# A cross-feature tower: four of layer 1's seven groups in high and low parts, and VectorE's accumulator with two columns of each field side by side

### Which function is being tuned?

```python
# e: (1024, 40, 16), gathered from 40 tables by ids; k0: (128, 40, 40); k1, k2: (128, 128, 40)
def _L0_rec_ref(x0, k0, k1, k2):
    x, outputs = x0, []
    for k in (k0, k1, k2):
        x = jnp.einsum('bhd,bmd,ohm->bod', x, x0, k)
        outputs.append(jnp.sum(x, axis=-1))
    return jnp.concatenate(outputs, axis=1)
z = _L0_rec_ref(e, k0, k1, k2)                     # (1024, 384)
h = jnp.concatenate([z, dense_ctx], axis=1)        # 16 more columns
h = jnp.maximum(h @ W_top1 + b_top1, 0.0)          # 512
h = jnp.maximum(h @ W_top2 + b_top2, 0.0)          # 256
y = h @ W_top3                                     # (1024, 1)
```

### Which lines change?

Groups 5 and 6 of layer 1 are taken in high and low parts as groups 0 and 1 were, from quad 5 on; for that the pairs are cut as 2, 2, 1, 2 groups and three of them stand at other slots, ScalarE and VectorE make a second `rows_high` and `rows_low` in each quad, and the weights' low parts `k0l` take the place of `k0s`. `sums` and `acc`, so far halves of one tensor, become two; `acc` holds, for each two columns of the output, the two values of field 0, of field 1, and so on, so that the four terms of a column lie 8 bytes apart (512 before). In the first five blocks, where GpSimd's sums are not the accumulator's seed, `merge` adds them to `acc` first and then reduces four terms, where it reduced eight.

```diff
@@ -47,12 +47,17 @@
 FIRST = GROUPS
 ROWS = M + M // 2
 HALF_ROWS = M + M // 2 + M // 10
-PAIRS = ((0, 2), (2, 4), (4, 6), (6, 7))
+PAIRS = ((0, 2), (2, 4), (4, 5), (5, 7))
+PAIR_OF = [i for i, (first, end) in enumerate(PAIRS) for g in range(first, end)]
 HALF_PARTS = (0, 2, 4, 7)
-SPLIT_FROM, SPLIT_GROUPS = 5, PAIRS[0][1]
+SPLIT_FROM, SPLIT_PAIRS = 5, (PAIRS[0], PAIRS[3])
+SPLIT_PLACE = {g: k for k, g in enumerate(g for first, end in SPLIT_PAIRS for g in range(first, end))}
+SPLIT_GROUPS = len(SPLIT_PLACE)
+K0_LOWS_AT = {(4 * SPLIT_FROM - 6, 9): 0, (4 * SPLIT_FROM - 4, 1): 1}
 NA = [5] * BLOCKS
@@ -104,8 +109,8 @@
 GATHERS_AT = [min((QUADS - 2) * EACH, 3 + int(_t * EACH / JB) + min(int(_t / 2), EACH - 3)) for _t in _times]
-FRONT = {"first": (-17,), "pair": (-14, -1, 2, 5), "layer1": (1, 3, 5, 7, 8, 10, 11), "scalars": (17,),
-         "ec": (17,), "x1_high": (12,), "x1_low": (13,), "z1": (14,), "rows_high": (-9,), "rows_low": (-6,)}
+FRONT = {"first": (-17,), "pair": (-14, -2, 1, 3), "layer1": (1, 3, 5, 7, 8, 10, 11), "scalars": (17,),
+         "ec": (17,), "x1_high": (12,), "x1_low": (13,), "z1": (14,), "rows_high": (-9, 5), "rows_low": (-6, 7)}
 FRONT_OF_2 = {"first": (1,), "pair": (3, 6, 9, 11), "layer1": (9, 11, 13, 15, 17, 19, 20), "scalars": (4,),
               "ec": (5,), "x1_high": (21,), "x1_low": (22,), "z1": (23,)}
 FRONT_OF_3 = {"first": (-8,), "pair": (-6, -2, 2, 6), "layer1": (1, 3, 5, 7, 8, 10, 11), "scalars": (-3,),
@@ -198,10 +203,11 @@
         rotated_odd, rotated_late = shared("rotated1", [P, GROUPS + 1, QC])
         rotated = [rotated_even, rotated_odd]
         rows_low = [late_low, rotated_late]
-        rows_high = sb("rows_high", [GP, SPLIT_GROUPS, QC], F32R)
-        k0s = sb("k0s", [GP, GROUPS, P])
+        rows_high = sb("rows_high", [GP, max(end - first for first, end in SPLIT_PAIRS), QC], F32R)
+        k0s, k0l = shared("k0s", [GP, GROUPS, P])
         k0h = sb("k0h", [GP, SPLIT_GROUPS, P], F32R)
-        k0l = sb("k0l", [GP, SPLIT_GROUPS, P], F32R)
         x1h = [sb(f"x1h{i}", [P, QC], F32R) for i in range(2)]
         x1l = [sb(f"x1l{i}", [P, QC], F32R) for i in range(2)]
         ec = [sb(f"ec{i}", [P, JB, M]) for i in range(4)]
@@ -211,9 +217,9 @@
         scaled = sb("scaled", [P, RING, QC])
         k0b = scaled[0:GP, 0:2, :].rearrange("p a b -> p (a b)")[:, 0:GROUPS * P]\
             .rearrange("p (g o) -> p g o", g=GROUPS)
-        partial = sb("partial", [P, 2, 2 * MC, P])
-        acc = partial[:, :, 0:MC, :]
-        sums = partial[:, :, MC:2 * MC, :].rearrange("p a k o -> p a (k o)")
+        sums = sb("sums", [P, 2, QC])
+        acc = sb("acc", [P, 2, P // 2, MC, 2])
         x2 = [sb(f"x2{i}", [P, P]) for i in range(2 * GB)]
         mask = sb("mask", [P, BB])
         ebd = [sb(f"ebd{i}", [P, JB, BB, M1]) for i in range(2)]
...
@@ -551,22 +558,26 @@
             def layer1(v, g):
                 n, at, cols = UNITS[v]
-                pe.wait_ge(pair_ready, len(PAIRS) * v + g // 2 + 1)
+                pe.wait_ge(pair_ready, len(PAIRS) * v + PAIR_OF[g] + 1)
                 if g == 0 and v:
                     pe.wait_ge(z1_out, v)
                     grams = grams_before(place("layer1", 0, v))
                     if grams:
                         pe.wait_ge(upper_out, grams)
-                if n >= SPLIT_FROM and g < SPLIT_GROUPS:
-                    pe.wait_ge(k0l_ready, 1)
-                    pe.wait_ge(rows_low_ready, n - SPLIT_FROM + 1)
-                    nc.tensor.matmul(x1_ps[:], k0h[:, g, :], rows_high[:, g, :], start=(g == 0), stop=False)
-                    nc.tensor.matmul(x1_ps[:], k0l[:, g, :], rows_high[:, g, :], start=False, stop=False)
-                    nc.tensor.matmul(x1_ps[:], k0h[:, g, :], rows_low[n % 2][0:GP, g, :], start=False, stop=False)\
+                start, stop = g == 0, g == GROUPS - 1
+                if n >= SPLIT_FROM and g in SPLIT_PLACE:
+                    k = SPLIT_PLACE[g]
+                    i = 0 if g < SPLIT_PAIRS[0][1] else 1
+                    pe.wait_ge(k0l_ready, i + 1)
+                    pe.wait_ge(rows_low_ready, len(SPLIT_PAIRS) * (n - SPLIT_FROM) + i + 1)
+                    high = rows_high[:, g - SPLIT_PAIRS[i][0], :]
+                    nc.tensor.matmul(x1_ps[:], k0h[:, k, :], high, start=start, stop=False)
+                    nc.tensor.matmul(x1_ps[:], k0l[:, g, :], high, start=False, stop=False)
+                    nc.tensor.matmul(x1_ps[:], k0h[:, k, :], rows_low[n % 2][0:GP, g, :], start=False, stop=stop)\
                         .then_inc(l1_step, 1)
                     return
                 nc.tensor.matmul(x1_ps[:, at:at + cols], k0s[:, g, :], rotated[n % 2][0:GP, g, at:at + cols],
-                                 start=(g == 0), stop=(g == GROUPS - 1)).then_inc(l1_step, 1)
+                                 start=start, stop=stop).then_inc(l1_step, 1)
             def layer2(kind, b, c, met=set()):
                 n, j, v = b // JB, b % JB, UNIT_OF_BLOCK[b]
@@ -714,11 +725,13 @@
                     act.wait_ge(ec_ready, 1 + sum(place("ec", 0, w) < here for w in range(1, len(UNITS))))
                 nc.scalar.copy(f_ps[0:GP, 0:cols], rotated[n % 2][0:GP, FIRST, at:at + cols]).then_inc(first_copied, 1)
-            def take_rows(v):
-                n, at, cols = UNITS[v]
-                act.wait_ge(pair_ready, len(PAIRS) * v + 1)
-                act.wait_ge(l1_step, GROUPS * (v - 1) + SPLIT_GROUPS)
-                nc.scalar.copy(rows_high[:], rotated[n % 2][0:GP, 0:SPLIT_GROUPS, :]).then_inc(rows_high_ready, 1)
+            def take_rows(v, i):
+                n, at, cols = UNITS[v]
+                first, end = SPLIT_PAIRS[i]
+                act.wait_ge(pair_ready, len(PAIRS) * v + PAIRS.index(SPLIT_PAIRS[i]) + 1)
+                act.wait_ge(l1_step, GROUPS * v + (SPLIT_PAIRS[0][1] if i else 0))
+                nc.scalar.copy(rows_high[:, 0:end - first, :], rotated[n % 2][0:GP, first:end, :]).then_inc(rows_high_ready, 1)
             def take_scalars(v):
                 n, at, cols = UNITS[v]
@@ -825,10 +838,12 @@
                         elif name == "x1_high":
                             take_x1(v)
                         elif name == "rows_high":
-                            take_rows(v)
+                            take_rows(v, i)
                     if (b, u) == (4, 0):
                         act.wait_ge(k0_ready, 1)
-                        nc.scalar.copy(k0h[:], k0s[:, 0:SPLIT_GROUPS, :]).then_inc(k0h_ready, 1)
+                        for first, end in SPLIT_PAIRS:
+                            last = nc.scalar.copy(k0h[:, SPLIT_PLACE[first]:SPLIT_PLACE[end - 1] + 1, :], k0s[:, first:end, :])
+                        last.then_inc(k0h_ready, 1)
                     if (b, u) in HIGHS_AT:
                         split(HIGHS_AT[b, u])
             def take_layer(done):
@@ -883,11 +898,13 @@
                 nc.vector.tensor_tensor(x1l[n % 2][:, at:at + cols], x1_ps[:, at:at + cols],
                                         x1h[n % 2][:, at:at + cols].bitcast(F32), ALU.subtract).then_inc(x1l_ready, 1)
-            def take_rows(v):
-                n, at, cols = UNITS[v]
-                dve.wait_ge(rows_high_ready, n - SPLIT_FROM + 1)
-                nc.vector.tensor_tensor(rows_low[n % 2][0:GP, 0:SPLIT_GROUPS, :], rotated[n % 2][0:GP, 0:SPLIT_GROUPS, :],
-                                        rows_high[:].bitcast(F32), ALU.subtract).then_inc(rows_low_ready, 1)
+            def take_rows(v, i):
+                n, at, cols = UNITS[v]
+                first, end = SPLIT_PAIRS[i]
+                dve.wait_ge(rows_high_ready, len(SPLIT_PAIRS) * (n - SPLIT_FROM) + i + 1)
+                nc.vector.tensor_tensor(rows_low[n % 2][0:GP, first:end, :], rotated[n % 2][0:GP, first:end, :],
+                                        rows_high[:, 0:end - first, :].bitcast(F32),
+                                        ALU.subtract).then_inc(rows_low_ready, 1)
             def take_z1(v):
                 n, at, cols = UNITS[v]
@@ -906,16 +923,17 @@
                         dve.wait_ge(x2_ready, b - 1)
                 for k in range(MC):
                     m = (NA[b] + c) * MC + k
-                    into = acc[:, b % 2, k, :]
+                    into = acc[:, b % 2, :, k, :]
+                    made = y_dve[i % YD][:, k * P:(k + 1) * P].rearrange("p (o r) -> p o r", r=2)
                     if c == 0 and b < LATE_SUMS:
-                        nc.vector.tensor_scalar(into, y_dve[i % YD][:, k * P:(k + 1) * P], ec[n % 4][:, j, m:m + 1], None,
+                        nc.vector.tensor_scalar(into, made, ec[n % 4][:, j, m:m + 1], None,
                                                 ALU.mult).then_inc(acc_step, 1)
                         continue
                     if c:
                         dve.wait_ge(acc_step, MC * (i - 1) + k + 1)
-                    nc.vector.scalar_tensor_tensor(out=into, in0=y_dve[i % YD][:, k * P:(k + 1) * P],
```

(27 more changed lines are left out.)

### Where does the old version spend its time?

One profiled execution on the slowest core, in us unless ns is written; L12 is line 12 of the kernel. 1 busy time (PEld: TensorE's weight loads), 2 busy tenths in 40 slices (PEclk: granted clock), 3 DMA queues, 4 the chain that ended last, 5 costly groups with the idle time before them and its releaser, 6 DMA issues.

```text
span 1266.5 us, 20890 instructions
## 1 busy us (share of the span) xinstructions
PE 1233.1 (97%) x5536; PEld 947.1 (75%) x5536; DVE 1051.1 (83%) x2970; ACT 884.7 (70%) x2837; POOL 994.6 (79%) x843
## 2 busy tenths in 40 slices
PE   2999999999999999999999999999999999999999
PEld 1776777777778777777777777777778877787777
DVE  4898899898875989989984898999896689878973
ACT  4665777777755777777873778777774777758872
POOL 7878898888975889988884898888886688856640
PEclk9999999999999999999999999999999999999999
DMA  6423632233330333332222332222333023332000
GB/s 175 101 63 85 154 68 59 68 73 72 72 72 3 72 72 72 72 72 68 53 51 47 71 68 56 48 60 63 70 72 72 15 63 68 72 70 55 4 1 1
DMA packets 130303, 81.37 MB, mean 64 GB/s; under 512 B 91255, under 2 KB 98935, under 8 KB 130056
## 3 DMA queue, kind: packets, MB, share of 16 engines
q1 hardware_dynamic: 119794, 77.27, 25.6%
q0 software_dynamic: 10240, 2.64, 2.8%
q10 hardware_dynamic: 150, 0.12, 0.0%
HBM read 73.42 MB, written 3.94 MB: 61 GB/s over the span
## 4 chain that ended last, share of the span: by engine, by line
PE 87%; POOL 4%; DVE 4%; issue 2%; DMA 2%; ACT 1%; SPq 0%; POOLq 0%; DVEq 0%; ACTq 0%
PE y_dve L589 11%; PE y_act L589 10%; PE y_dve L590 10%; PE y_dve L591 10%; PE y_act L590 10%; PE y_act L591 10%; PE x_ps L568 10%; PE g_ps L633 6%; DVE partial L916 2%; POOL partial L519 2%; POOL e L479 2%; PE g_ps L619 2%; PE f_ps L619 1%; DVE x L928 1%; PE x_ps L564 1%
## 5 line engine op out<-in xcount | busy, mean ns | idle before, releaser
L750 ACT ACTIVATE scaled<-y_act,ec 128x128 f32<-128x128 f32 x2556 | 725.7, 386 | 312.0 <-PE y_act L591 311.3
L916 DVE SCALAR_TENSOR_TENSOR partial<-y_dve,ec,partial 128x128 f32<-128x128 f32 x2544 | 696.4, 341 | 169.2 <-PE y_dve L591 128.6
L519 POOL TENSOR_TENSOR partial<-partial,scaled 128x512 f32<-128x512 f32 x383 | 517.5, 1351 | 85.0 <-ACT scaled L750 57.4
L479 POOL DMA_INDIRECT e<-in_table,ids_all x320 | 306.2, 957 | 58.1 <-issue 24.1
L589 PE MATMUL y_dve<-k1h,x1h 128*128 128x512 f32 x641 | 295.9, 462 | 3.0 <-DVE partial L916 1.8
L589 PE MATMUL y_act<-k1h,x1h 128*128 128x512 f32 x639 | 281.8, 441 | 1.8 <-issue 1.2
L590 PE MATMUL y_dve<-k1l,x1h 128*128 128x512 f32 x641 | 250.7, 391 | 0.0
L591 PE MATMUL y_dve<-k1h,x1l 128*128 128x512 f32 x641 | 250.0, 390 | 0.0
L590 PE MATMUL y_act<-k1l,x1h 128*128 128x512 f32 x639 | 249.8, 391 | 0.0
L591 PE MATMUL y_act<-k1h,x1l 128*128 128x512 f32 x639 | 249.1, 390 | 0.0
L519 POOL TENSOR_TENSOR partial<-scaled 128x512 f32<-128x512 f32 x128 | 166.9, 1304 | 82.4 <-ACT scaled L750 74.5
(11 more groups left out here) (142 smaller groups left out, 779.4 us busy)
## 6 DMA issues: line engine op xcount, KB each, us to landing
rotated<-e_rows SPq DMA_DIRECT2D x93, 560.0 KB
rotated<-e_rows SPq DMA_DIRECT2D x93, 80.0 KB
e<-in_table,ids_all POOLq DMA_INDIRECT x320, 6.2
ebd<-ec SPq DMA_DIRECT2D x256, 10.0 KB
G<-in_k_t SPq DMA_DIRECT2D x5, 512.0 KB, 5.6
k<-in_k_t SPq DMA_DIRECT2D x1, 2560.0 KB, 16.3
e_rows<-e SPq DMA_DIRECT2D x31, 80.0 KB, 2.4
e_rows<-e SPq DMA_DIRECT2D x31, 40.0 KB, 2.9
```

What stands on the lines that cost most here:

```text
L479: pool.indirect_dma_start(e[n % 3][:, g * D:(g + 1) * D], None, table, bass.IndirectOffsetOnAxis(ap=ids_all[:, n, g:g + 1], axis=0))\
L519: nc.gpsimd.tensor_tensor(into, first, scaled[:, i % RING, :], ALU.add).then_inc(sum_step, 1)
L750: ins = nc.scalar.activation(scaled[:, i % RING, k * P:(k + 1) * P], y_act[i % YA][:, k * P:(k + 1) * P], ACT.Copy, scale=ec[n % 4][:, j, ...
L916: nc.vector.scalar_tensor_tensor(out=into, in0=y_dve[i % YD][:, k * P:(k + 1) * P], scalar=ec[n % 4][:, j, m:m + 1], in1=into if c else su ...
```

### How long did it take before?

| | before |
|---|---|
| median of 3 runs (lowest to highest) | 1268.14 us (1267.74 to 1268.6) |
| the profiled execution, its span | 1268.26 us, 1266.5 us |
| busy over the span | PE 1233.1 us (97%), DVE 1051.1 (83%), POOL 994.6 (79%), ACT 884.7 (70%) |
| busy from 400 to 650 us | PE 250.00 us, DVE 227.28, POOL 220.36, ACT 191.96 |
| TensorE's granted clock | 1.00 in every stretch |
| chain that ended last | PE 87%, POOL 4%, DVE 4%; by line: layer 2's six passes (L589 to L591) 62%, layer 1's float32 matmuls (L568) 10%, layer 3 (L633) 6% |
| idle of PE before its instructions | 22.3 us once at the start, for the first rows; all else together under 10 us |

### What was predicted before the run?

TensorE was taken to bound the kernel, busy for all of 400 to 650 us, if VectorE keeps up. The sum was 1268.1 - 9.7 - 1 = 1257.4 us; predicted 1257.5 us, between 1253.5 and 1264.

### What happened to the run time?

New time over old: 1.0247, so slower.

| | before | after |
|---|---|---|
| median of 4 runs | 1268.37 us | 1299.24 us (1298.12 to 1304.85) |
| ratio to before, 95% interval | | 1.0247 [1.0230, 1.0263] |
| span of the profiled execution | 1266.5 us | 1296.8 us |
| busy PE, DVE, POOL, ACT | 1233.1, 1051.1, 994.6, 884.7 us | 1231.3, 1071.0, 1017.6, 909.8 us |
| TensorE's granted clock | 1.0 | 0.999 |

The change made the kernel 30.9 us slower, where 10.9 us less were predicted. (Later comparisons were made beside their own runs of the kernel before, at 1268.66 to 1268.88 us.)

The account below looks back on a forecast made before the run.

Parts of the forecast that it names:

- two more split groups in 27 quads save 54 x 0.18 = 9.7 us: Layer 1 on TensorE: a split group is 0.18 us shorter than a float32 group, taking 9.7 us off the path.
- The merge falls to 0.68 us or less: VectorE's merge, 1.07 us before, takes 0.68 us or less with elements 8 bytes apart; 123 merges give back 48 us.
- the sum leaves the multiply-adds at 341 ns: The forecast sum counts no dearer multiply-adds on VectorE, though they now write and read pieces of 8 bytes.
- The cheap merges give about 1 us on the path: Merges of about 2 us in the first five blocks and the last merge, on the tail: together 1 us less.
- VectorE's load stays where it was, so it keeps up: VectorE: 44 us of added subtractions against 48 us given back by the merges, so its load stays where it was.
- what crowds the slots of layer 1 costs some tenths: Short waits in layer 1, from pairs and the second subtraction crowding its slots, may take some tenths back.
- The subtraction costs 1.63 us, 44 us in all: VectorE gains one subtraction of 1.63 us in each of the 27 quads, 44 us.
- The way to slower: VectorE's multiply-adds 15% dearer add 4 us to 33 in 36 per quad; time near 1300 us; slower overall 0.11.

### Why was the prediction wrong?

The main cause: VectorE's second subtraction in a quad, some 2.1 us in the middle of a stretch in which VectorE already runs almost without a pause, holds TensorE up. With that instruction and the wait for it taken out (the third pass of groups 5 and 6 then reads the high rows) and all else of the change kept, the kernel took 1257.5 us in place of 1299.2: 27 instructions carry 41.7 us. The trace accounts for nearly all of that: 35.0 us of waits before layer 1's group 5, and in each of the 22 about 0.23 us more that the restart costs (the last pass before one started at 431.78, the first after it at 433.68 and the second at 433.99, where each step takes 0.23: 1.75 us lost, of which 1.52 are the wait), together 40 us. With the split undone and the new accumulator kept it took 1265.1 us, and with the split kept and the old accumulator put back 1300.4: the layout has no part in the loss.

Point by point:

- *TensorE is the bound, and two more split groups in 27 quads save 54 x 0.18 = 9.7 us.* The saving is right. Without the second subtraction a quad took 34.61 us in place of 34.97, 0.36 less for two groups.
- *The merge falls to 0.68 us or less, and the sum leaves the multiply-adds at 341 ns.* Right: 675 and 345 ns. The Trainium skill's page "SBUF — State Buffer" (Door 1: The DMA port swizzle) says that two hits on each 16-byte line keep full bandwidth; the trace agrees, with 1066 ns at neighbours 512 bytes apart and 675 at 8.
- *The cheap merges give about 1 us on the path.* Low: with the split undone and the layout kept the kernel took 1265.1 us beside 1268.7, 3.5 us less (1 to 4 by the interval).
- *VectorE's load stays where it was, so it keeps up; what crowds the slots of layer 1 costs some tenths.* This is the step that failed. The load did stay near: 1071 us busy, against 1051. But I compared sums over the kernel, and the question was when each step ends. The merges give their time back one by one, over the whole quad; the second subtraction takes 2 us at one place, right behind two full pairs, a half pair, a merge and the multiply-adds of four chunks (423.18 to 431.44 us, with one pause of 0.56), and TensorE needs its result three slots later. VectorE began it 0.57 us before TensorE wanted it and ended it 1.52 us too late. The tenths in all were 1.75 us, 22 times.
- *The subtraction costs 1.63 us, 44 us in all.* Undersized: 1.98 us in the mean, 2.1 where it mattered, and the subtractions together took 107.0 us in place of 44.0, 63 more. It was 1.20 to 1.30 us where at most 0.2 us of an add of GpSimd's was still ahead of it. The 1631 ns of the kernel before were the price at the moments at which that kernel issued it, not the cost of the instruction: with the split undone and the new accumulator kept, the one subtraction that was left took 2.01 us.
- *The way to slower: multiply-adds 15% dearer, near 1300 us.* The time came out there, at 1299, by luck and by another way: they became 1% dearer. A rival whose number fits is not thereby the cause; with the old layout and its 341 ns put back the kernel still took 1300.4 us.

My first explanation from the traces, that the result only comes too late for TensorE, was half of it. With TensorE not waiting for the subtraction at all, and all slots as in the change, the kernel took 1286.8 us and waited 26 us at the gram matmuls, which need VectorE's `z1`: in that order VectorE has no slack from one quad's pairs to its `z1`, and the subtraction holds up everything behind it.

The slots matter too. With the pairs three or four slots earlier the kernel took 1285.0 us, and with the subtraction two slots earlier as well 1284.1. TensorE's wait for the subtraction fell from 35.0 us to 2.1 and to nothing. Both lie some 27 us above 1257.5, and by the trace that is nearly all not the second subtraction's. It is a wait for a bank in each quad, 1.0 us with the restart, ahead of it and behind the quad's first subtraction (groups 0 and 1) and a pair, which both orders put back to back, so that VectorE emptied no bank for 3.1 us. In the order of the change eight multiply-adds stand between those two, and there is no such wait. An order with early pairs and these two apart was not run, so whether the second subtraction would then fit in whole is open.

How much of the loss is the subtraction's collision with GpSimd is not settled either. By the trace it is 0.8 to 0.9 us of each instruction of 2.1. Cut to an eighth of its columns the subtraction took 1.0 us on average (0.27 with GpSimd idle), and the kernel 1275.9 us, 18.4 above the one without it. A whole one took about as long, 1.2 us, where no add was ahead; so an estimate from these two is that some 18 of the 41.7 us would be left without the collision. No run took the collision away and left the subtraction at its place.

### What carries over to other kernels?

When an engine at 90% gets a new step, don't ask whether its sum still fits: lay its instructions of one period end to end, beside the places where the bounding engine needs each result, and look how far it is behind at the new one. A gain spread over the period doesn't pay for a cost at one point, and three banks didn't bridge 3.1 us in which none was emptied. Take the step out once to see what it carries, and let the bounding engine pass it once without waiting: if a wait comes back at the next place where the two engines meet, it is a backlog and not only a late result. When moving steps leaves a wait, look whether it stands behind the step in question or ahead of it; if ahead, it is the new order's own.

### What did the runs show of the hardware?

A subtraction of two SBUF operands on VectorE waited for GpSimd's add under way: 120 x 128 elements took 0.27 us with GpSimd idle and 1.17 us when issued in an add, ending 0.15 us after it. One of 120 x 1024 took the longer the more of GpSimd's adds was left when it began: 1.28 us with 0.20 left (at 687.21 us of the kernel after), 1.44 with 0.36 (at 380.29) and 2.09 with 1.02 (at 431.44). The multiplications of the pairs, as large but with one operand in PSUM, took 1.20 to 1.25 us in every profile. The Trainium skill's page "SBUF — State Buffer" (Who interferes with whom) says that a VectorE instruction with two SBUF inputs contends with a GpSimd instruction that reads SBUF, and that one with at most one doesn't; the trace agrees, with the 0.27 and 1.17 us and the steady 1.20 to 1.25. The same page (SBUF: two separate sides) has whichever starts first keep the shared ports for its whole instruction while the other blocks; the end right behind the add's fits that. One record doesn't fit it as plainly: with the pairs and the subtraction moved ahead, the subtraction is recorded 0.03 us before the first of two adds (426.35 and 426.38) and still took 2.41 us. The blocking goes both ways: two adds in a row took 2.72 us, and 3.56 where a subtraction ran in them (POOL and DVE of the kernel after):

```profile
418.78 3.56 POOL L526 TENSOR_TENSOR sums<-sums,scaled 128x512 f32<-128x512 f32 x2
```

```profile
419.10 2.07 DVE L905 TENSOR_TENSOR rotated_late<-rotated,rows_high 120x1024 fp32r<-120x1024 f32 x1
```
